# Reordering the products of a chunk and the VectorE queue in a 49-chunk gated MLP with fused later layers

## What was changed

In TensorE's queue the first gate product (P1) of the next chunk is put ahead of the last up product, the two down products of the second half stand in a row after P2, and the second down product of the first half follows the last up product. In VectorE's queue seed_z is separated from recombine; mixing, router and sums of inputs stand between them; recombine (which writes c) stands ahead of the making of the weights' low part, and that (gate_up_low) now comes last in a chunk, behind both hidden_low and ahead of the next seed_z. ScalarE's loop is moved to match, with take_p5 ahead of take_t0 and the high part of the weights ahead of that of the down weights.

```diff
@@ ScalarE @@
+            seed_y(PLAIN)
+            split_sum(0, 3)
             for c in range(PLAIN, ALL):
-                seed_y(c)
-                if c == PLAIN:
-                    split_sum(0, 3)
-                else:
-                    hidden_high(c - 1, 1)
-                    hidden_high(c - 1, 0)
+                take_p5(c)
                 take_t0(c)
-                take_p5(c)
                 if c == PLAIN:
                     gate_up_high(3)
                 gelu_step(c, 0)
-                down_high(c)
                 if c + 2 <= LAST:
                     gate_up_high(c + 2)
+                down_high(c)
...
                 gelu_step(c, 1)
-            seed_y(LAST)
-            hidden_high(ALL - 1, 1)
-            hidden_high(ALL - 1, 0)
+                seed_y(c + 1)
+                hidden_high(c, 1)
+                hidden_high(c, 0)
+            take_p5(LAST)
             take_t0(LAST)
-            take_p5(LAST)
@@ VectorE @@
             def recombine(c):
-                seed_z(c)
                 dve.wait_ge(p7_done, fast(c))
...
             for c in range(PLAIN, ALL):
-                if c > PLAIN:
-                    hidden_step(c - 1, 1)
-                    hidden_step(c - 1, 0)
-                    down_low(c - 1)
-                    hidden_low(c - 1, 1)
-                    if c == CHUNKS + 1:
-                        x1(0, *X1_ORDER[2])
-                    hidden_low(c - 1, 0)
-                if c == CHUNKS + 1:
-                    x1(0, *X1_ORDER[3])
-                recombine(c)
-                if c == PLAIN + 1:
-                    gate_up_low(PLAIN + 2)
+                seed_z(c)
                 if c == PLAIN:
                     gate_up_low(PLAIN + 1)
-                elif c + 2 <= LAST:
-                    gate_up_low(c + 2)
...
+                recombine(c)
...
                 later_layers(c)
-            hidden_step(ALL - 1, 1)
-            hidden_step(ALL - 1, 0)
-            down_low(ALL - 1)
-            hidden_low(ALL - 1, 1)
-            hidden_low(ALL - 1, 0)
+                hidden_step(c, 1)
+                down_low(c)
+                hidden_step(c, 0)
+                hidden_low(c, 1)
+                hidden_low(c, 0)
+                if c == CHUNKS:
+                    for t, k in X1_ORDER[2:]:
+                        x1(0, t, k)
+                if c + 2 <= LAST:
+                    gate_up_low(c + 2)
@@ TensorE @@
+            def first_product(c):
+                gate_up_ready(c)
+                pe.wait_ge(gelu_done[0], c)
...
+                product_of(bank_x, G0, R1, c, True, False).then_inc(p1_done, 1)
...
+            first_product(PLAIN)
+            down(0, 0, (1,))
             for c in range(PLAIN, LAST + 1):
...
-                product_of(bank_x, G0, R1, c, True, False).then_inc(p1_done, 1)
...
                 product_of(bank_z, E1, R5, c, True, False).then_inc(p5_done, 1)
-                down(c - 2, 0, (1,))
...
                 product_of(bank_x, G1, R2, c, False, True).then_inc(gate_done[0], 1)
-                down(c - 1, 1, (0,))
+                down(c - 1, 1)
...
                 product_of(up, E3, R7, c, False, False).then_inc(p7_done, 1)
                 later_layers(c)
-                down(c - 1, 1, (1,))
-                down(c - 1, 0, (0,))
...
                 product_of(bank_z, E4, R3, c, False, True).then_inc(gate_done[1], 1)
+                down(c - 1, 0, (0,))
+                if c < LAST:
+                    first_product(c + 1)
+                else:
+                    down(c - 1, 0, (1,))
                 pe.wait_ge(c22_done, fast(c))
                 product_of(up, U1, R4 if c < LAST else LAST_R4, c, False, True).then_inc(up0_done, 1)
-            down(ALL - 1, 0, (1,))
+                if c < LAST:
+                    down(c - 1, 0, (1,))
```

More of the change, by code:

```diff
@@ L949, in gate_up_ready @@
                 pe.wait_ge(gul_done, c + 1)
+            def first_product(c):
+                gate_up_ready(c)
+                pe.wait_ge(gelu_done[0], c)
+                if c == CHUNKS:
+                    pe.wait_ge(xbl_done, 15)
+                if c == LAST:
+                    pe.wait_ge(xbl_done, 15 + len(X1_SPLITS))
+                product_of(bank_x, G0, R1, c, True, False).then_inc(p1_done, 1)
             def first_half():
```

## The computation

```python
def _gemma_mlp(x, gate_w, up_w, down_w):
    g = jnp.einsum('bsh,hi->bsi', x, gate_w)
    u = jnp.einsum('bsh,hi->bsi', x, up_w)
    return jnp.einsum('bsi,ih->bsh', jax.nn.gelu(g, approximate=True) * u, down_w)
...
# L0: 8 experts of inner width 1024, the top 2 of each batch row weighted, plus a shared one
x = x + _L0_cond_ref(x, cond_8, ...)
# L1: base product, bias and a LoRA term mixed over 8 experts
x = x + _L1_cond_ref(x, cond_8, ...)
# L2, L3: a product with masked weights mixed over 8 groups, plus bias
x = x + _L2_cond_ref(x, cond_8, ...)
x = x + _L3_cond_ref(x, cond_8, ...)
```

## The kernel as it stood

| | |
|---|---|
| median of 3 runs | 389.27 us |
| the profiled execution, its own time | 389.44 us |
| its span in the trace | 387.6 us |
| TensorE matmul busy | 383.9 us, 99% of the span |
| VectorE busy | 325.7 us, 84% |
| ScalarE busy | 263.3 us, 68% |
| GpSimd busy | 83.2 us, 21% |
| granted TensorE clock | 9 tenths or more of full speed in all 40 slices, mean 1.0 |
| TensorE waits on semaphores, in total | 0.9 us, one wait, at the start |

### Profiler output for the unedited kernel

The page is one execution under the profiler, slowest core; times in us unless marked ns, Lnnn a source line. Parts: engine busy times, 40 slices in busy tenths (PEclk is TensorE's granted clock), DMA queues, the critical chain, the costliest instruction groups (busy, mean ns, idle before and its releaser), DMA issues.

```text
span 387.6 us, 5888 instructions
## 1 busy us (share of the span) xinstructions
PE 383.9 (99%) x1707; PEld 316.0 (82%) x1707; DVE 325.7 (84%) x523; ACT 263.3 (68%) x479; POOL 83.2 (21%) x152
## 2 busy tenths in 40 slices
PE   8999999999999999999999999999999999999997
PEld 4888888888888888888888888888888888888885
DVE  4988898899899888888978888998898877899874
ACT  6777567767767666675677667566766666777745
POOL 0446112211311321221131113112211122211000
PEclk9999999999999999999999999999999999999999
DMA  5662212312312232231221112221211111200014
GB/s 195 222 222 55 70 41 75 101 44 68 97 54 68 67 111 68 74 105 42 68 82 42 41 41 87 93 68 57 67 41 43 41 46 51 68 16 14 14 48 171
DMA packets 19856, 28.84 MB, mean 74 GB/s; under 512 B 2672, under 2 KB 9456, under 8 KB 19824
## 3 DMA queue, kind: packets, MB, share of 16 engines
q1 hardware_dynamic: 19248, 27.73, 22.8%
q10 hardware_dynamic: 576, 0.73, 0.5%
HBM read 26.36 MB, written 2.10 MB: 73 GB/s over the span
## 4 chain that ended last, share of the span: by engine, by line
PE 99%; DVE 0%; issue 0%
PE gate L938 12%; PE gate L940 12%; PE gate L939 12%; PE acc L938 11%; PE acc L940 11%; PE acc L939 11%; PE up_even L938 5%; PE up_even L940 5%; PE up_even L939 5%; PE up_odd L938 5%; PE up_odd L940 5%; PE up_odd L939 5%; PE up_odd L1056 1%; PE gate L956 0%; PE up_even L956 0%; PE up_even L966 0%
## 5 line engine op out<-in xcount | busy, mean ns | idle before, releaser
L426 ACT ACTIVATE gelu<-gate 128x512 f32<-128x512 f32 x96 | 58.1, 606 | 50.5 <-PE gate L940 50.4
L366 POOL TENSOR_TENSOR gu_raw<-gu_raw 128x256 f32<-128x256 f32 x47 | 35.0, 745 | 261.1 <-DVE h_low L675 243.5
L938 PE MATMUL gate<-xb_high,gu_high 128*128 128x512 f32 x194 | 75.5, 389 | 0.0
L940 PE MATMUL gate<-xb_low,gu_high 128*128 128x512 f32 x194 | 75.5, 389 | 0.0
L939 PE MATMUL gate<-xb_high,gu_low 128*128 128x512 f32 x194 | 75.5, 389 | 0.0
L938 PE MATMUL acc<-h_high,dn_high 128*128 128x512 f32 x192 | 74.8, 390 | 0.0
L939 PE MATMUL acc<-h_high,dn_low 128*128 128x512 f32 x192 | 74.8, 389 | 0.0
L940 PE MATMUL acc<-h_low,dn_high 128*128 128x512 f32 x192 | 74.7, 389 | 0.0
L681 DVE TENSOR_TENSOR gate<-gate,t 128x512 f32<-128x512 f32 x47 | 32.9, 699 | 32.5 <-ACT p L462 32.5
L646 DVE TENSOR_TENSOR gu_low<-gu_raw,gu_high 128x896 fp32r<-128x896 f32 (+1 forms) x49 | 53.4, 1091 | 0.2
L411 ACT CAST gu_high<-gu_raw 128x896 fp32r<-128x896 f32 x47 | 45.2, 961 | 0.0
(11 more groups left out here) (170 smaller groups left out, 669.0 us busy)
## 6 DMA issues: line engine op xcount, KB each, us to landing
gu_raw<-w_gate_up SPq DMA_DIRECT2D x48, 256.0 KB, 2.7
dn_raw<-w_down SPq DMA_DIRECT2D x48, 128.0 KB, 2.0
g<-mix SPq DMA_DIRECT2D x16, 256.0 KB, 3.0
x<-xT SPq DMA_DIRECT2D x2, 512.0 KB, 5.5
outT<-y SPq DMA_DIRECT2D x4, 256.0 KB, 2.0
x<-xT ACTq DMA_DIRECT2D x2, 256.0 KB, 4.3
x<-xT SPq DMA_DIRECT2D x2, 256.0 KB, 4.6
m<-masks SPq DMA_DIRECT2D x1, 512.0 KB
```

The lines of the kernel that those rows point to most:

```text
L366: step(pool.tensor_tensor(gu_raw[:, s, E1:E3 + 1, :], gu_raw[:, s, U1:G0 + 1, :], gu_raw[:, s, U0:U0 + 1, :].to_broadcast([P, 2, P]), ALU. ...
L426: act.activation(gelu[:, t, :], (bank_x, bank_z)[t][:], ACT.Gelu_apprx_tanh).then_inc(gelu_done[t], 1)
L938: pe.matmul(out, w_high, v_high, start=start, stop=False, skip_group_check=True)
L940: return pe.matmul(out, w_high, v_low, start=False, stop=stop, skip_group_check=True)
```

## Expected

The prediction took TensorE to bound the kernel, busy 383.9 us of a 387.6 us span. Its terms summed as 389.3 + 0.45 + 0.2 + 0.2 = 390.1 us, with a range of 389.1 to 391.8.

## On the chip

About level: a run takes 0.28% more time than it did.

The changed kernel takes 390.47 us (median of 8 executions, 390.35 to 390.76), the kernel before in the same comparison 389.42 us (389.11 to 389.70). The ratio is 1.0028, with a 95% interval of 1.0017 to 1.0039: slower by about 1.05 us.

A forecast was written before the change was run, and what follows sets the result against it.

The forecast's parts named there:

- The first term: TensorE's wait for seed_z ahead of E4, with two accumulators added in chunk 24: 5.2 us against 4.7, put at 0.45 us.
- the second: At the first final tile: tiles begin 0.7 us sooner after P7, so some 0.2 us is waited for the low part.
- the third: Chunks 38, 39 and 41, where VectorE waits for ScalarE's operand without the low part filling it: may add 0.2 us together.
- The rival that VectorE and ScalarE run far enough ahead for no wait to appear: Across the kernel: no forecast wait appears and the 0.2 us idle inside goes, 389.1 us; no chance of its own given.
- E4: TensorE's product that waits for seed_z; seven products (4.7 us) were said to run between the last up product and it.
- an ordinary chunk: Between the last up product and E4: 4.0 us of VectorE's path against 4.7 on TensorE, keeping about 0.7 us.
- The time for ScalarE's cast: In the path to seed_z after the last up product: some 0.3 us allowed for ScalarE's cast, within the 4.0 us.
- the room in the kernel before: At the first final tile before the change: first low part ready at about 378.5 for a tile at 378.95.
- The way to a larger loss: Low part runs longer beside GpSimd's sums and seed_z comes late in every heavy chunk; no size or chance of its own.

## Afterwards

### Why the prediction was right, and where a term was off

The prediction expected 390.1 us, of which 0.45 us for a wait in chunk 25, 0.2 us for a wait ahead of the first final tile and 0.2 us for chunks 38, 39 and 41. The first term held, the second was much too small, and the third did not appear.

**What bounds the kernel.** The prediction said that TensorE is the bound, with 383.9 us busy in a span of 387.6 and only about 0.2 us idle inside, so that a new order could hardly gain anything. That held. The main cause of the measured loss is that TensorE, which had no wait after its start, now comes late at two places: 0.52 us in chunk 25, where VectorE's queue ahead of seed_z is too long, and 0.50 us ahead of the first final tile, where the last sums are made too late, with 0.13 us more on the third tile. That is 1.15 us in the trace, for 1.05 us between the medians of 390.47 and 389.42. With two x1 additions moved behind seed_z and, in the last step alone, P7 moved ahead of one down product, and everything else of the change left in, the kernel took 389.30 us, against 389.31 for the kernel before. The rival that VectorE and ScalarE run far enough ahead for no wait to appear (389.1 us) thus fell.

**The wait in chunk 25.** seed_z is VectorE's addition that the product E4 waits for. The prediction counted what VectorE does between the last up product and seed_z, 4.0 us in an ordinary chunk and 5.2 in chunk 25, where the two x1 additions take accumulators out, against 4.7 us of TensorE's work, and forecast a wait of 0.4 to 0.5 us. The trace shows 0.41 us and 0.11 us of slower restart. In detail the agreement is partly luck. The time for ScalarE's cast was put at 0.3 us, and the trace shows 0.13 us between one hidden_low and the next beyond the usual 0.60; the handover from VectorE to TensorE (0.06 us here) and the restart were left out. In ordinary chunks the forecast was that seed_z ends 0.7 us ahead of E4, and it ends 0.69 to 0.76 us ahead; before the change it was 1.32. One such chunk, seed_z and E4, first before and then after:

```profile
120.29 0.70 DVE L681 TENSOR_TENSOR gate<-gate,t 128x512 f32<-128x512 f32 x1 [0.71 <-ACT p L462]
122.31 0.39 PE L938 MATMUL gate<-xb_high,gu_high 128*128 128x512 f32 x1
```

```profile
120.19 0.69 DVE L677 TENSOR_TENSOR gate<-gate,t 128x512 f32<-128x512 f32 x1
121.57 0.39 PE L925 MATMUL gate<-xb_high,gu_high 128*128 128x512 f32 x1
```

In chunk 25 the queue went through with no gap of more than 0.05 us from 191.89 to 196.73 us. With the two additions moved behind seed_z the kernel took 390.02 us and the wait was gone; with the low part of the weights moved instead, it was gone as well, at 389.89 us in one execution. So the cause is the length of the queue ahead of seed_z.

**The wait at the end.** The first final tile waits for a chain on VectorE and ScalarE (the sum y, the x1 additions, a cast, the low part) that can start when the product P7 of the last step is done. The prediction said that the final tiles begin 0.7 us sooner after P7 and that some 0.2 us of this is waited. The mechanism was right, its size was not: 0.50 us was measured, plus 0.13 on the third tile. The final tiles are now due 2.72 us after P7 instead of 3.40. The term that was mis-sized is the room in the kernel before: the tile at 378.95 less a low part ready at 378.5 made 0.45 us, rounded and without the handover. Between the low part's end and the tile's start the trace shows 0.14 us even when TensorE is waiting, and the low part ended at 378.57, so the true room was 0.24 us. That leaves 0.68 - 0.24 = 0.44 us, against 0.42 measured, and the restart adds 0.08. With P7 put one product sooner in the last step alone, the kernel took 389.84 us, 0.63 us less than with the change.

**Chunks 38, 39 and 41.** The prediction added 0.2 us for chunks in which VectorE waits for ScalarE's operand. That step failed: TensorE has no wait there. VectorE does stand idle for 1.36 us in each of them, and seed_z of the next chunk (39, 40 and 42) comes later for it. In chunks 39 and 40, however, 12 small matmuls of the later layers stand between P7 and E4 and push E4 back as well, by 1.44 us, a time that the prediction does not mention. In chunk 39 the kernel after has on VectorE

```profile
303.52 0.69 DVE L677 TENSOR_TENSOR gate<-gate,t 128x512 f32<-128x512 f32 x1
```

and on TensorE

```profile
304.35 0.39 PE L927 MATMUL up_odd<-xb_low,gu_high 128*128 128x512 f32 x1
304.58 0.28 PE L925 MATMUL up_even<-xb_high 128*128 128x256 f32 x1
...
306.01 0.40 PE L925 MATMUL gate<-xb_high,gu_high 128*128 128x512 f32 x1
```

seed_z ends at 304.21, 1.80 us ahead of E4, and in chunk 40 it ends 1.48 us ahead. Without the 12 matmuls these would be about 0.37 and 0.04 us, the second less than the handover, so chunk 40 owes its room to them. In chunk 42, which has no such matmuls, the room was still 0.52 us, and in chunk 43 it was 0.48, the least from chunk 38 on.

**How close the total came.** The prediction's terms add up to 0.85 us, and the trace shows 1.15: 0.2 us too much for chunks 38, 39 and 41 and some 0.4 us too little at the end partly cancel, which is luck. The forecast total of 390.1 us lies 0.37 us under the 390.47 measured; 0.12 us of that is that the kernel before took 389.42 us in the comparison and not 389.3.

**The way to a larger loss.** The prediction named the low part running longer beside GpSimd's sums. It did run longer, 1.17 us instead of 1.09 in most chunks, but the room of 0.7 us was enough for that. In chunk 25 itself it took 1.08 us, so this had no part in the wait.

### What to carry to other kernels

When an engine is busy for nearly its whole span and a reorder takes no work off it, there is little to gain, and the steps to look at are the exceptional ones. Here the ordinary chunk kept 0.7 us of room, and the loss came from the one chunk with 1.2 us of extra VectorE work and from the last step, whose consumer moved 0.68 us nearer. For each thing the bound engine waits for, compare in the heaviest and in the last step the work queued ahead of it with the matmuls now in between. Take the handover (0.06 and 0.14 us here) off the room, and where nothing is left of it add the restart (about 0.1 us) to the wait. Work that is needed late, like the weights' low part of the chunk after next, is best kept behind the short work that is needed soon: moving it there in the one heavy chunk was enough to end the wait.

### What the runs showed of the hardware

GpSimd's busy time rose from 83.2 to 113.8 us, though its program is the same. One of its additions (L368, 47 times) grew from a mean of 491 ns to 1131 ns, which is 30 us, nearly all of the rise. The rows of a chunk of the kernel after show with what it now coincides, first GpSimd, then VectorE:

```profile
118.58 0.74 POOL L366 TENSOR_TENSOR gu_raw<-gu_raw 128x256 f32<-128x256 f32 x1 [4.94 <-DVE h_low L671]
119.40 1.19 POOL L368 TENSOR_TENSOR gu_raw<-gu_raw 128x128 f32<-128x128 f32 x1
```

```profile
118.49 0.69 DVE L671 TENSOR_TENSOR h_low<-up_even,h_high 128x512 fp32r<-128x512 f32 x1
119.10 1.17 DVE L642 TENSOR_TENSOR gu_low<-gu_raw,gu_high 128x896 fp32r<-128x896 f32 x1
```

The addition at L368 starts 0.30 us into VectorE's low part, whose two inputs are in SBUF, and ends 0.32 us after it, at 120.59; less its usual 0.46 us that is a start at 120.13, 0.14 us before the low part's end at 120.27. The sum before it, at L366, starts beside an instruction with one of its two inputs in PSUM, is under way when the low part starts, and keeps its 0.74 us. In chunk 25, where the x1 additions (one input in PSUM) ran in place of the low part, L368 took 0.46 us. The Trainium skill, page "SBUF — State Buffer", section "Who interferes with whom", says that a VectorE instruction with two SBUF inputs contends with a GpSimd instruction that reads SBUF, and calls the shared port pair "an exclusive lock". For L368 the trace agrees to about 0.14 us (1.19 against 0.46 us). It does not show a full block the other way round: the mixing of weights on VectorE, with two SBUF inputs too, starts in this chunk 0.13 us after GpSimd's addition at L369, which runs on for 0.34 us, and takes 0.89 us against a median of 0.74 before, only 0.14 longer. The low part, which starts before L368, takes 1.17 us against 1.09. Neither lengthening stood in front of one of the two waits.

A TensorE wait also costs more than its gap: after the waits of 0.41 and 0.42 us the next matmul came 0.34 and 0.31 us later instead of 0.227, with no wait of its own in the trace. It is not a share of the wait: at the third tile a matmul only 0.07 us late was followed by a step of 0.34 us too.
